# A message-passing layer: the softmax division moved to the tail groups, the scan cut into smaller stages, the slots of the second product reordered

**Trace summary.** The page is one execution under the profiler, slowest core; times in us unless marked ns, Lnnn a source line. Parts: engine busy times, 40 slices in busy tenths (PEclk is TensorE's granted clock), DMA queues, the critical chain, the costliest instruction groups (busy, mean ns, idle before and its releaser), DMA issues.

```text
span 2285.7 us, 28844 instructions
## 1 busy us (share of the span) xinstructions
PE 1913.7 (84%) x10101; PEld 1033.2 (45%) x10101; DVE 1456.0 (64%) x2505; ACT 636.7 (28%) x878; POOL 766.9 (34%) x871
## 2 busy tenths in 40 slices
PE   6544679998859797979797979797979999999998
PEld 5212335554435444444444444444444545545554
DVE  5675587635476868686868686858685464454632
ACT  1332031413132323232323222222223142231320
POOL 2355223363634232323242323232333323233210
PEclk9976899999979898989898989898989999999999
DMA  5010101131202020201020101010211202102000
GB/s 214 15 56 32 60 13 48 8 52 22 56 10 75 11 73 14 70 23 61 23 61 23 61 23 61 23 61 23 62 32 50 75 20 68 54 27 81 20 20 27
DMA packets 54082, 103.33 MB, mean 45 GB/s; under 512 B 21301, under 2 KB 38626, under 8 KB 54034
## 3 DMA queue, kind: packets, MB, share of 16 engines
q0 software_dynamic: 15680, 70.13, 9.8%
q1 hardware_dynamic: 38354, 32.57, 4.9%
HBM read 64.19 MB, written 39.19 MB: 45 GB/s over the span
## 4 chain that ended last, share of the span: by engine, by line
PE 42%; DVE 30%; issue 12%; ACT 7%; POOL 5%; DMA 3%; DVEq 0%; POOLq 0%; ACTq 0%; SPq 0%
PE pa L640 4%; PE pa L641 4%; PE pa L642 4%; PE ps L622 4%; PE ps L623 4%; PE ps L624 4%; DVE ebuf L1149 3%; ACT ops_all L726 3%; PE pc L640 2%; PE pc L642 2%; PE pc L641 2%; DVE hid L970 2%; DVE ebuf L1133 2%; DVE ops_all L969 2%; DVE ebuf L1142 2%
## 5 line engine op out<-in xcount | busy, mean ns | idle before, releaser
L640 PE MATMUL pa<-w2c,ops_all 128*128 128x384 f16 x960 | 323.6, 337 | 218.7 <-DVE ops_all L969 152.3
L641 PE MATMUL pa<-w2c,ops_all 128*128 128x384 f16 x960 | 323.4, 337 | 0.0
L642 PE MATMUL pa<-w2c,ops_all 128*128 128x384 f16 x960 | 323.0, 337 | 0.0
L622 PE MATMUL ps<-xth,w1h 128*128 128x500 f16 x720 | 271.5, 377 | 13.2 <-ACT hid L717 11.1
L623 PE MATMUL ps<-xtl,w1h 128*128 128x500 f16 x720 | 270.5, 376 | 0.0
L624 PE MATMUL ps<-xth,w1l 128*128 128x500 f16 x720 | 270.3, 375 | 0.0
L368 POOL TENSOR_TENSOR xin<-xin,hrow 128x768 f32<-128x768 f32 x80 | 156.3, 1977 | 272.1 <-ACT hrow L697 272.1
L979 DVE TENSOR_TENSOR ops_all<-hid,ops_all 128x1000 f16<-128x1000 f32 x120 | 152.6, 1272 | 147.4 <-ACT ops_all L726 147.0
L967 DVE TENSOR_TENSOR ops_all<-hid,ops_all 128x500 f16<-128x500 f32 x120 | 90.5, 754 | 234.1 <-ACT ops_all L721 232.8
L717 ACT ACTIVATE hid<-ps,vcol 128x500 f32<-128x500 f32 x120 | 88.8, 765 | 536.7 <-PE ps L624 473.9
L640 PEld LDWEIGHTS pa<-w2c,ops_all 128*128 128x128 f16 x960 | 96.1, 100 | 294.2 <-DVE ops_all L969 164.0
(11 more groups left out here) (239 smaller groups left out, 3785.5 us busy)
## 6 DMA issues: line engine op xcount, KB each, us to landing
agg_scratch<-ebuf SPq DMA_DIRECT2D x30, 250.0 KB, 2.4
ebuf<-agg_scratch SPq DMA_DIRECT2D x10, 750.0 KB, 4.5
w2c<-L_gnn_W_dram SPq DMA_DIRECT2D x6, 768.0 KB, 7.7
ops_all<-L_gnn_W_dram SPq DMA_DIRECT2D x3, 1536.0 KB, 19.9
ebuf<-L_gnn_W_dram SPq DMA_DIRECT2D x12, 384.0 KB, 3.7
out_dram<-base,idx_s POOLq DMA_INDIRECT x80, 3.7
cutp<-cut_scratch SPq DMA_DIRECT2D x10, 125.5 KB, 3.6
ebuf<-dst_dram SPq DMA_DIRECT2D x5, 244.1 KB
```

What stands on the lines that cost most here:

```text
L622: pe.matmul(o[:, 0:GW], w1h[:, k, col], xth[:, k, :], start=(k == 0), stop=False)
L640: pe.matmul(o[:, 0:HALF], rows_h, w2c[:, 0, weights, m, :], start=(begins and m == 0), stop=False, skip_group_check=True)
L641: pe.matmul(o[:, 0:HALF], rows_h, w2c[:, 1, weights, m, :], start=False, stop=False, skip_group_check=True)
L642: mm = pe.matmul(o[:, 0:HALF], rows_l, w2c[:, 0, weights, m, :], start=False, stop=(m == MH - 1), skip_group_check=True)
```

**Timings so far.**

- median of 3 runs: 2281.36 us (2279.01 to 2286.01)
- the profiled execution: 2287.42 us, span 2285.7 us
- TensorE (PE) busy: 1913.7 us, 84% of the span
- VectorE (DVE) busy: 1456.0 us, 64%
- GpSimd (POOL) busy: 766.9 us, 34%
- ScalarE (ACT) busy: 636.7 us, 28%
- chain that ended last: PE 42%, DVE 30%, issue 12%, ACT 7%, POOL 5%, DMA 3%
- mean granted TensorE clock: 0.934 of full speed

**Reference program.**

```python
h = jnp.maximum(_layernorm(x, axis=-1), 0.0)            # x: 10000 x 768, float32
msg = jax.nn.relu(h[src]) + EPS_MSG                     # 2500 edges
alpha = segment_softmax(msg * t, dst, N)                # e / (s[seg] + 1e-16), per feature
agg = jax.ops.segment_sum(msg * alpha, dst, num_segments=N)
z = (agg + h) @ W1 + b1                                 # 768 -> 1536
z = jax.nn.relu((z - mean) * jax.lax.rsqrt(var + EPS_BN) * gamma + beta)
z = z @ W2 + b2                                         # 1536 -> 768
return x + (h + z)
```

**Change tried.**

- The scan no longer divides. It stores the sum of the exponentials and the weighted sum for every edge (a second scratch tensor), and `quotient` divides in the groups before each tail group, with the rest of the mask (a large number added to the sum) read from a third one.
- A scan has 6 stages for each third of the features in place of 7, one stage for each hidden block or slot, and the stage stands ahead of `sums_low` in a hidden block. Small copies of the carries become a maximum of the value with itself. The edge messages are made by ScalarE in place of VectorE.
- The 14 slots have one common order: the first two of either half come first, in four different banks, and of the first three slots the last one or two of six chunks are put behind the other chunks of these three.
- Transposes of the next group are spread over more slots in the tail; the edge transposes stand one slot later, the third behind the last slot.
- The edge sort's comparisons are halved into 40 steps and spread over groups 0, 1 and 2; the scattering of edges on GpSimd is cut in two, around the rows' moves, and so is the gathering of the remaining rows' numbers.

```diff
-    SLOTS = 7
-    SCAN_STEPS = 10
+    SLOTS = 14
+    SCAN_STEPS = 7
     SCAN_EXP = 4
-    STAGES = 7
+    STAGES = 6
     JOB_SLOT = (0, 1, 2, 4, 5, 6)
-    EDGE_SLOT = 11
+    TAIL_SLOT = (0, 1, 2, 5, 8, 11)
+    QUOTIENT_SLOT = (2, 3, 4, 6, 7, 9)
+    SCAN_SLOT = (0, 1, 2, 4, 5, 6, 7, 8, 9, 11, 12, 13)
+    EDGE_SLOT = 12
+    ORDER_SLOT = 9
+    COUNT_SLOT = 7
     assert NG * GW == N and ET * R == E and EDGE_END + 1 < TAIL and N < P * NJ and W1W == 512
-    SLOT = ((0, 0, 0, True), (1, 1, 1, True), (3, 6, 0, False), (6, 3, 2, True), (4, 4, 0, False), (5, 2, 2, False),
-            (2, 5, 0, False))
-
-    READ_OUT = (-7, -5, 1, -1, 3, 4, 5)
-
-    ADDED = ((0, 0), (0, 0), (0, 1), (1, 1), (1, 1), (0, 1), (1, 0))
+
+    SLOT = ((0, 0, 0, 0, True, 0, 0), (0, 1, 1, 2, True, 0, 0), (1, 0, 0, 1, True, 0, 0), (1, 1, 1, 3, True, 0, 0),
+            (0, 3, 6, 0, False, 0, 1), (0, 6, 3, 2, True, 1, 1), (0, 4, 4, 0, False, 1, 1), (0, 5, 2, 2, False, 0, 1),
+            (0, 2, 5, 0, False, 1, 0),
+            (1, 3, 6, 1, False, 0, 1), (1, 6, 3, 3, True, 1, 1), (1, 4, 4, 1, False, 1, 1), (1, 5, 2, 3, False, 0, 1),
+            (1, 2, 5, 1, False, 1, 0))
+
+
+    FIRST_PART = (MH - 1, MH - 1, MH - 2)
...
             def agg_put(e):
-                wait(sp, agg_ready, THIRDS * e)
+                wait(sp, sums_out, 16 * THIRDS * e)
                 sp.dma_start(cutp[:, :], cut_dram[bass.ds(PW * e, PW + 1)].partition_broadcast(P)).then_inc(cut_in, 16)
                 for i in range(THIRDS):
+                    two, at = slice(2 * i, 2 * i + 2), bass.ds(PW * e, PW)
+                    wait(sp, sums_ready, THIRDS * e + i + 1)
+                    sp.dma_start(sums_dram[two, :, at].rearrange("c p e -> p c e"), row_b[:, :, 1:PW + 1]).then_inc(sums_out, 16)
                     wait(sp, agg_ready, THIRDS * e + i + 1)
-                    sp.dma_start(agg_dram[2 * i:2 * i + 2, :, bass.ds(PW * e, PW)].rearrange("c p e -> p c e"),
-                                 msg[:, 2 * i:2 * i + 2, :]).then_inc(agg_out, 16)
+                    sp.dma_start(agg_dram[two, :, at].rearrange("c p e -> p c e"), msg[:, two, :]).then_inc(agg_out[i], 16)
             agg_put(0)
...
             def agg_get(q):
                 for p in range(2):
-                    wait(sp, xl_ready, KC * q + KH * p)
-                    sp.dma_start(msg, agg_dram[:, :, bass.ds(GW * (q - TAIL) + PW * p, PW)].rearrange("c p e -> p c e")).then_inc(agg_back, 16)
+                    wait(sp, quot_step, 3 * (KC * (q - TAIL) + KH * p))
+                    sp.dma_start(cutp[:, 0:PW], far_dram[bass.ds(GW * (q - TAIL) + PW * p, PW)].partition_broadcast(P)).then_inc(cut_in, 16)
+                    for k in range(KH):
+                        two, at = slice(2 * k, 2 * k + 2), bass.ds(GW * (q - TAIL) + PW * p, PW)
+                        wait(sp, xl_ready, KC * q + KH * p + k - 2)
+                        sp.dma_start(msg[:, two, :], agg_dram[two, :, at].rearrange("c p e -> p c e")).then_inc(agg_back[k], 16)
+                        sp.dma_start(sums[:, two, :], sums_dram[two, :, at].rearrange("c p e -> p c e")).then_inc(agg_back[k], 16)
...
-            def second_product(g, slot):
-                q, s = slot // SLOTS, slot % SLOTS
-                rows, weights, bank, begins = SLOT[s]
-                o = (pa[q], pq, pc)[bank]
-                wait(pe, fin_step, 2 * SLOTS * g + SLOTS * q + READ_OUT[s])
-                for m in range(MH):
+            def second_product(g, slot, chunks):
+                q, rows, weights, bank, begins = SLOT[slot][0:5]
+                o = (pa[0], pa[1], pq, pc)[bank]
+                if 0 in chunks:
+                    before_it = [s for s in range(slot) if SLOT[s][3] == bank]
+                    wait(pe, fin_step, SLOTS * g + before_it[-1] + 1 if before_it else SLOTS * (g - 1) + LAST_READ[bank] + 1)
+                    if begins and bank >= 2 and not before_it:
+                        wait(pe, relu_done, MC * g + MC - 4 + bank + 1)
+                for m in chunks:
                     if slot == 0:
                         wait(pe, opa_ready, MH * g + m + 1)
                         if isinstance(g, int) and g == 0:
                             pe.wait_ge(w2_ready, m + 1)
-                    if slot == 2:
+                    if slot == 4:
                         wait(pe, op_ready, MH * g + m + 1)
                     rows_h, rows_l = (ops_all[:, at:at + P] for at in (((7 * i + rows) * MH + m) * PW + R * q for i in range(2)))
                     pe.matmul(o[:, 0:HALF], rows_h, w2c[:, 0, weights, m, :], start=(begins and m == 0), stop=False, skip_group_check=True)
                     pe.matmul(o[:, 0:HALF], rows_h, w2c[:, 1, weights, m, :], start=False, stop=False, skip_group_check=True)
                     mm = pe.matmul(o[:, 0:HALF], rows_l, w2c[:, 0, weights, m, :], start=False, stop=(m == MH - 1), skip_group_check=True)
-                mm.then_inc(mm2_done, 1)
+                if MH - 1 in chunks:
+                    mm.then_inc(mm2_done, 1)
...
-            def group(g, nxt=True, edges=None, order=False):
+            def group(g, nxt=True, edges=None, order=False, jobs=JOB_SLOT):
                 first_product(g)
-                for slot in range(2 * SLOTS):
-                    if nxt and slot in JOB_SLOT:
-                        transpose_job(g + 1, JOB_SLOT.index(slot))
-                    if order and slot == EDGE_SLOT - 1:
+                for slot in range(SLOTS):
+                    if nxt and slot in jobs:
+                        transpose_job(g + 1, jobs.index(slot))
+                    if order and slot == ORDER_SLOT:
                         place_order(g)
                     if edges is not None and slot >= EDGE_SLOT:
                         edge_job(edges, g + 1, slot - EDGE_SLOT)
-                    second_product(g, slot)
+                    second_product(g, slot, range(FIRST_PART[slot]) if slot < len(FIRST_PART) else range(MH))
+                    if slot == len(FIRST_PART) - 1:
+                        for s in range(len(FIRST_PART)):
+                            second_product(g, s, range(FIRST_PART[s], MH))
+                if edges is not None:
+                    edge_job(edges, g + 1, 2)
...
+            def edge_messages(e):
+                for n in range(KH):
+                    wait(act, e_tr_done, KH * e + n + 1)
+                    wait(act, agg_out[n], 16 * e)
+                    wait(act, scan_step, SCAN_STEPS * (THIRDS * (e - 1) + n + 1))
+                    act.activation(msg[:, 2 * n:2 * n + 2, :], pst[n % 2][:, 0:GW].rearrange("p (i n) -> p i n", i=2), ACT.Identity,
+                                   bias=eps_col[:, 0:1]).then_inc(e_msg_ready, 1)
...
+            def quotient(q, at):
+
+                n = at // 2
+                p, k = chunk_job(q, n)
+                two, done = slice(2 * k, 2 * k + 2), 3 * (KC * (q - TAIL) + n)
+                if at % 2 == 0:
+                    wait(dve, cut_in, 16 * (NE + 2 * (q - TAIL) + p + 1))
+                    wait(dve, agg_back[k], 32 * (2 * (q - TAIL) + p + 1))
+                    dve.scalar_tensor_tensor(sums[:, two, :], sums[:, two, :], EPS_SUM, spread(cutp[:, 0:PW], [P, 2, PW], 1),
+                                             ALU.add, ALU.add).then_inc(quot_step, 1)
+                    wait(dve, quot_step, done + 1)
+                    dve.reciprocal(sums[:, 2 * k, :], sums[:, 2 * k, :])
+                else:
+                    dve.reciprocal(sums[:, 2 * k + 1, :], sums[:, 2 * k + 1, :]).then_inc(quot_step, 1)
+                    wait(dve, quot_step, done + 2)
+                    dve.tensor_tensor(msg[:, two, :], msg[:, two, :], sums[:, two, :], ALU.mult).then_inc(quot_step, 1)
+
             def x_sum(q, n):
                 p, k = chunk_job(q, n)
                 wait(dve, tr_done, KC * q + n + 1)
-                wait(dve, agg_back, 16 * (2 * (q - TAIL) + p + 1))
+                wait(dve, quot_step, 3 * (KC * (q - TAIL) + n + 1))
...
+            def scan_stage(e, at):
+
+                i, s = at // STAGES, at % STAGES
                 two = slice(2 * i, 2 * i + 2)
                 if s == 0:
+                    if i == 0:
+                        wait(dve, cut_in, 16 * (e + 1))
+                    else:
+                        wait(dve, sums_out, 16 * (THIRDS * e + i))
+                    wait(dve, e_msg_ready, KH * e + i + 1)
+                    dve.tensor_tensor(row_b[:, :, 0], carry[:, 0, two], carry[:, 0, two], ALU.max)
+                    scan(e, i, 1, dve.tensor_scalar(row_a, msg[:, two, :], tcol[:, 0:1], None, ALU.mult))
+                    for c in range(2):
+                        ins = dve.tensor_tensor_scan(row_b[:, c, 1:PW + 1], cutp[:, 0:PW], row_a[:, c, :], carry[:, 0, 2 * i + c:2 * i + c + 1],
+                                                     ALU.add, ALU.max)
+                    scan(e, i, 2, ins)
                 if s == 1:
```

(161 more changed lines are left out.)

59 lines of the change are left out of this document (30 added, 29 removed).

**After the run.** New time over old: 1.0285, so slower.

| | before | after |
|---|---|---|
| median | 2283.69 us (4 runs, 2279.01 to 2288.46) | 2347.47 us (4 runs, 2340.0 to 2360.53) |
| ratio | | 1.0285, 95% interval 1.0234 to 1.0337: slower |
| span of the profiled execution | 2285.7 us | 2344.8 us (execution 2346.55 us) |
| VectorE busy in the span | 1456.0 us | 1422.6 us |

What follows compares the result with a forecast made beforehand. TensorE, waiting for VectorE, was to set the end: 2281 us less 170 for the edge groups gave 2111, with a little held back 2118 us; tail divisions zero net, sort's 5 against DMA waits' 5. Range 2050 to 2200.

Steps and rivals of the forecast that it cites:

- the deferred chunks would cover six to seven microseconds of waiting per group: Second product: 14 of 84 chunks put ahead of the last ones, 6 to 7 us, cover most of the wait left.
- ten edge groups would give back about 170 us: Edge groups: with work taken off VectorE, 5 of some 22 us waiting remain; ten groups return about 170 us, clock included.
- 5 us in all for new waits on transfers: Whole kernel: new DMA waits were to take about 5 us, against perhaps 5 us gained by the sort.
- the 17 forecast: Each edge group: of some 22 us waiting, 5 us were to remain; ten groups give back about 170 us.
- the divisions would cost nothing in the tail: Five tail groups: some 28 us of VectorE work each, half in the hidden blocks' chain, hidden by the filler: zero net.
- 28 forecast: Five tail groups: divisions with additions and products were to add some 28 us of VectorE work to each.
- The rival in the prediction: Divisions stretch five tail groups by 28 us each (+140), edge groups gain only 11 each (-110): 2311 us; slower had 0.04.
- the spread sort would give 5 us: First groups: the edge sort, spread over one more group, was to give perhaps 5 us.

**Why the prediction was wrong.**

**The main cause.** The changed kernel is 2.85% slower for two reasons that overlap. The first is the divisions: the five tail groups 14 to 18, which now hold them, became 57 us longer, and the divisions added alone to the kernel before gave 2345.6 us against 2286.6. The second is the deferral, the last one or two of six chunks that the change puts behind the others in each of the first three slots of the second product: these chunks stand in TensorE's order behind the third transpose of the next group's rows, which waits for VectorE, so what VectorE gave up in the edge groups was not turned into time. With the deferral taken out of the changed kernel it took 2285.2 us, as the kernel before (ratio 0.9993); with the third transpose moved behind the deferred chunks, and in the groups ahead of the tail the fourth to sixth one slot later too, it took 2247.8 us (0.9829), divisions and all. The parts do not add up: without the divisions the changed kernel took 2307.0 us, 40 us less and not 59, and without the deferral its tail groups took 494 us, 30 less. No run leaves out both at once. The other groups nearly cancel in the changed kernel: groups 0 to 4 came out 17 us longer, groups 5 to 13 and 19 14 us shorter.

**That the deferred chunks would cover six to seven microseconds of waiting per group: wrong, and the step that mattered most.** The prediction counted 14 chunks as filler (5, 5 and 4 of the first three slots, ahead of the deferred ones) that would leave 5 of an edge group's 22 us of waiting and hide the divisions in the tail. It did not read what stands between them in TensorE's order. The first slot's five chunks need no wait. The second slot's bank still holds a block of the first product, and its first chunk waited 2.4 us for ScalarE to read that. Ahead of the third slot stands the third transpose, and it waited 6.6 us for the low part of the next group's first rows, which VectorE makes only when all hidden blocks are through. By then the data of the deferred chunks had long been there: VectorE had the last block's parts ready 6.9 us before the transpose (1881.9 and 1888.8 us in one tail group). So the third slot's chunks were no filler, and the deferred chunks of the first two slots, which could have run in the wait, stood behind it. VectorE in its turn stood 4.6 us for the first finished sum. The page "TensorE: Matmul & The Clock Gate" of the Trainium skill, section "Step-by-step: what each phase is for", says that matrix multiplications stay in program order and only weight loads are pulled ahead; the traces agree, chunks whose data was there did not pass the waiting transpose.

**That ten edge groups would give back about 170 us: the relief was right, the time did not follow.** VectorE's busy time in eight edge groups fell from 669.7 to 543.2 us, and in a middle edge group the parts of its last hidden block came 7.1 us after the end of the first product where they had come 15.2 us after it. Yet the groups took 892.9 us in place of 901.0. TensorE's wait of 12 us per group for the last blocks and 2 for finished sums became up to 4.6 for the third transpose, some 3 for the transpose of the rows of the second half (ScalarE has a step of the scan ahead of them), up to 1.5 for the bank, and some 3 for the edge messages, which ScalarE now makes behind the last slot. The forecast had 5 us in all for new waits on transfers; ScalarE alone waited 40.5 us, in nine waits, for the store of earlier aggregates before it could write an edge message, though not all of that reached TensorE. With the third to sixth transposes one slot later these groups took 836.4 us, 8 us less per group than before and not the 17 forecast: 2.4 us for the rows of the second half and some 3.5 for the edge messages stay, and 3.6 for the edge rows, where it was 3.0 in the kernel before.

**That the divisions would cost nothing in the tail: wrong.** The work was sized rightly: VectorE's busy time in five tail groups rose from 234.9 to 362.4 us, 25 us per group against 28 forecast. The fault was to look at its share of busy time and to credit the filler. In the tail the pairs of hidden blocks already came in a cycle close to TensorE's, with waits of at most 2.3 us; the divisions lengthened the cycle of a pair of blocks to 8.1 us, above the 7.6 that TensorE takes for one, and the low part of the next rows came 14.8 us after the first product in place of 10.8. With only the divisions in the blocks left out, the tail took 500 us in place of 524, with all left out 482. So those between the slots count too: finished sums wait behind reciprocals of 1.7 us, and TensorE waited up to 2.9 us for them. The rival in the prediction, the divisions' full work in the tail (140 us) against a small gain in the edge groups (110 us), forecast 2311 us and pointed the right way. Its sizes were off, too: the tail became 57 us longer and the edge groups 5 to 12 some 8 us shorter, and the harm done by the deferral was not in it.

**That the spread sort would give 5 us: not borne out.** Groups 0 to 2 became 14.5 us shorter, group 3 22.5 us longer, and with the sort put back group 3 was at 105.4 us again. The time then was 2340.6 us, within the interval of the changed kernel, so what the sort costs in all is not settled. Group 4 stayed 9 us longer with the sort put back; with the transposes later it took 128.6 us, near the 127.9 before, so the order of transposes and deferred chunks has a part in it.

**Clock.** The stalls cost twice. Behind the 6.6 us wait the granted clock was 0.50, the lower of TensorE's two levels (1.2 GHz): six multiplications of 384 columns took 0.53 us each and started 0.32 us apart, where ahead of the wait, at 2.4 GHz, they took 0.33 and started 0.16 apart. In the tail stretch the mean granted clock was 0.95 against 0.99 before, and TensorE was busy 468.3 us for the same work in place of 450.6: 18 of the 57 us are slower work and the other 39 are waiting. In groups 5 to 12 of the changed kernel the clock was 0.94; with the transposes later it was 0.97, and TensorE was busy 757.3 us in place of 778.1.

**What to carry to other kernels.**

Filler put ahead of a late chunk hides only what stands ahead of the first instruction that waits for the same late engine: write down the engine's order with every wait in it, and count the filler up to there. An engine that is half idle in a stretch is not free in it; ask how long its cycle is beside that of the engine it feeds, and add new work only where that leaves room. When two engines wait for each other in turn, moving a few transposes by one slot (100 us here) can be worth more than taking a fifth of the work off one of them.

**What was not expected of the hardware.**

In the kernel before, one copy of two columns on VectorE (L1124) took 0.156 us at best and 1.791 at worst, with a mean of 0.87 in the edge groups, while three other copies of the same size never took more than 0.21 us. What sets the long ones apart is GpSimd: all 13 of the 30 that took over 1 us ran beside one of its additions over 768 columns (some 1.8 us long) and ended 0.03 us after it; of the 17 short ones, one touched such an addition. The changed kernel's form, a maximum of the value with itself, is not proof against it. It took 0.148 to 0.156 us each time in that place, but without the deferral one such maximum came beside an addition:

```profile
1284.58 1.93 POOL L402 TENSOR_TENSOR base<-xin,b2row 128x768 f32<-128x768 f32 x1 [3.05 <-DMA out_dram<-base,idx_s]
1284.77 1.77 DVE L1196 TENSOR_TENSOR ebuf<-carry 128x2 f32<-128x2 f32 x1
```

The same holds for VectorE operations of 0.41 us on two operands of 250 columns that took about 2 us: 20 in the kernel before and 45 in the changed one, every one beside such an addition. Not every operation is touched: reciprocals took 1.7 us beside one too. In each of the changed kernel's groups 5 to 12 and 14 to 18 two of these long operations lie in the fifth of the six pairs of hidden blocks, some 3 us on the way to the last block's parts. No run moved GpSimd's additions, so what that costs the kernel is not shown.
